# Attention scores as four products over 128 rows, with operands laid out in F2 and the mask joined in three parts

**Profile.** One profiled execution on the slowest core, in us unless ns is written; L12 is line 12 of the kernel. 1 busy time (PEld: TensorE's weight loads), 2 busy tenths in 40 slices (PEclk: granted clock), 3 DMA queues, 4 the chain that ended last, 5 costly groups with the idle time before them and its releaser, 6 DMA issues.

```text
span 755.6 us, 10540 instructions
## 1 busy us (share of the span) xinstructions
PE 740.0 (98%) x3724; PEld 642.6 (85%) x3724; DVE 391.4 (52%) x814; ACT 296.8 (39%) x469; POOL 401.3 (53%) x265
## 2 busy tenths in 40 slices
PE   9999999999989999999999999999999999999994
PEld 7999999997767788878888888888888888888883
DVE  6799994446359937792241423232232423232975
ACT  5663333434459833743233232232232332324312
POOL 2047887884568844365444544544544544445941
PEclk9999999999999999999999999999999999999998
DMA  8984455546310154934233233232232332324302
GB/s 322 416 318 134 117 140 139 139 113 182 77 1 1 16 209 112 382 121 141 84 112 111 83 111 106 88 111 99 96 111 90 104 111 87 108 83 167 112 28 84
DMA packets 36055, 97.58 MB, mean 129 GB/s; under 512 B 12150, under 2 KB 13943, under 8 KB 35510
## 3 DMA queue, kind: packets, MB, share of 16 engines
q1 hardware_dynamic: 26064, 92.42, 34.8%
q0 software_dynamic: 9616, 4.61, 4.4%
q10 hardware_dynamic: 342, 0.13, 0.1%
HBM read 89.59 MB, written 7.55 MB: 129 GB/s over the span
## 4 chain that ended last, share of the span: by engine, by line
PE 70%; DMA 10%; POOL 7%; DVE 7%; issue 4%; ACT 1%; SPq 0%; POOLq 0%; DVEq 0%; ACTq 0%
PE bank L1270 19%; PE bank L1272 18%; PE bank L1271 18%; DMA count_table<-found,place_at 7%; PE bank L1529 5%; PE bank L1526 4%; POOL count_table L552 3%; DVE junk L963 3%; DMA raw<-weights 3%; DVE w_lo L901 2%; POOL mask_table L528 2%; POOL late_table L540 2%; PE bank L1368 2%; PE bank L1292 1%; PE bank L1354 1%
## 5 line engine op out<-in xcount | busy, mean ns | idle before, releaser
L502 POOL TENSOR_TENSOR w_lo<-raw,w_hi 128x1024 fp32r<-128x1024 f32 x84 | 211.0, 2515 | 208.6 <-ACT w_hi L648 180.6
L648 ACT ACTIVATE w_hi<-raw 128x1024 fp32r<-128x1024 f32 x100 | 105.8, 1058 | 201.2 <-PE bank L1272 197.1
L1272 PE MATMUL bank<-w_hi,mean_lo 128*128 128x512 f32 x378 | 148.3, 392 | 0.0
L1271 PE MATMUL bank<-w_lo,mean_hi 128*128 128x512 f32 x378 | 148.2, 392 | 0.0
L1270 PE MATMUL bank<-w_hi,mean_hi 128*128 128x512 f32 x378 | 147.0, 389 | 0.0
L1210 DVE TENSOR_TENSOR bank<-bank,rcount 128x384 f32<-128x384 f32 x64 | 36.2, 566 | 194.0 <-PE bank L1529 193.8
L552 POOL DMA_INDIRECT count_table<-found,place_at x51 | 86.7, 1701 | 49.1 <-DMA count_table<-found,place_at 41.5
L1272 PEld LDWEIGHTS bank<-w_hi,mean_lo 128*128 128x128 f32 x378 | 70.9, 188 | 14.9
L1271 PEld LDWEIGHTS bank<-w_lo,mean_hi 128*128 128x128 f32 x378 | 70.9, 188 | 13.7
L1270 PEld LDWEIGHTS bank<-w_hi,mean_hi 128*128 128x128 f32 x378 | 71.0, 188 | 13.4
L901 DVE TENSOR_TENSOR w_lo<-raw,w_hi 128x1024 fp32r<-128x1024 f32 x51 | 62.3, 1222 | 12.4 <-ACT w_hi L648 6.5
(11 more groups left out here) (219 smaller groups left out, 1409.8 us busy)
## 6 DMA issues: line engine op xcount, KB each, us to landing
raw<-weights SPq DMA_DIRECT2D x137, 512.0 KB, 3.3
count_table<-nothing SPq DMA_DIRECT2D x8, 576.0 KB, 14.0
a_hi<-count_table SPq DMA_DIRECT2D x1, 4608.0 KB, 14.7
ahead<-weights SPq DMA_DIRECT2D x4, 512.0 KB, 11.7
keys_b<-key_row POOLq DMA_DIRECT2D x1, 1728.0 KB, 15.5
raw<-weights SPq DMA_DIRECT2D x6, 256.0 KB, 7.7
keys_a<-key_row POOLq DMA_DIRECT2D x1, 1536.0 KB, 10.8
x<-x_nat SPq DMA_DIRECT2D x1, 1536.0 KB, 6.8
```

Of the source, the lines that this page charges most:

```text
L502: g.tensor_tensor(w_lo[:, s], raw[:, s], w_hi[:, s], ALU.subtract).then_inc(lo_split, 1)
L648: a.activation(w_hi[:, s], raw[:, s], ACT.Copy).then_inc(hi_split, 1)
L1271: mm(dst, l_hi, r_lo, start=False, stop=False)
L1272: return mm(dst, l_lo, r_hi, start=False, stop=stop)
```

**Old kernel.**

| | before |
|---|---|
| median of 3 runs | 756.33 us |
| profiled execution: its time, its span | 757.29 us, 755.6 us |
| PE, DVE, ACT, POOL busy | 740.0, 391.4, 296.8, 401.3 us |
| granted TensorE clock, mean | 0.997 |
| stages on PE: V2 begins, first scores, last scores | 174.2, 182.5, 261.8 us |
| one unit of F2 on PE, interval | 4.16 us |
| GpSimd issues counts ahead of the heads at | 174.75, 180.07, 184.11, 190.20, 195.10, 198.46 us |
| and between the first steps' scalings at | 201.97, 205.47, 209.02 us |
| chain that ended last | PE 70%, DMA 10%, POOL 7%, DVE 7% |

**Computes.**

```python
# layer 0: attention over a graph
q = x @ wq.T + bq;  k = x @ wk.T + bk;  v = x @ wv.T + bv            # F1
q2 = heads(q @ wiq.T + biq);  k2 = heads(k @ wik.T + bik)            # F2
v2 = heads(v @ wiv.T + biv)                                          # V2
scores = einsum('hnd,hmd->hnm', q2, k2) / 8 + mask                   # mask: -inf, or a weight per edge type
x = layernorm(x + (softmax(scores) @ v2).merged() @ wo.T + bo)
# layer 1: eight relations, each a mean over edges (sum / count), times weight[r]; a gate
u = x @ root + bias + sum_r (mean of x over edges of type r) @ weight[r]
x = layernorm(x + tanh(u) * z + x * (1 - z));  z = concat(u, x) @ w_gate + b_gate
```

**Patch.** Before, a score step makes three products for each of two heads, on 64 of the 128 rows each; the two heads' products are issued in pairs. After, q's tile of a head holds the high part in one half of the partitions and the low part in the other, and k's tile holds the same part in both halves, so two products over 128 rows (with k's high part and with its low part) make one head's scores, four a step; the product of the two low parts is now included. ScalarE and VectorE write q's tiles and k's first four (p < 4) in halves of partitions while F2 runs. k's last four tiles are written plainly and laid by 32 copies on SyncE's queue. The semaphore of the scores counts heads instead of steps. The mask's two tables are joined by thirds, between the first logits. GpSimd sends five counts alone instead of six, and two more in the loop.

```diff
-ALONE = 6
+ALONE = 5
+COUNTS_IN_HEADS = tuple(g for g in range(24) if g % 2 or g >= 20)
 # SyncE, behind the weight loads up to unit 51
+            def lay_k(p):
+                for e in range(2):
+                    for low in range(2):
+                        twice, to = twice_at(p, e, low)
+                        for half in range(2):
+                            sp.dma_start(twice[rows_of(half), to].bitcast(F32),
+                                         k_part(p, low)[rows_of(e), :].bitcast(F32)).then_inc(laid[p - RING], 16)
+            sp.wait_ge(unit_done, U_V2)
+            lay_k(4)
+            lay_k(5)
+            sp.wait_ge(score_done, 2 * 4 * NT)
+            lay_k(6)
+            lay_k(7)
 # GpSimd
-                for _ in range(COUNTS_IN_V2[g_] if g_ < EARLY else g_ % 2):
+                for _ in range(COUNTS_IN_V2[g_] if g_ < EARLY else g_ in COUNTS_IN_HEADS):
 # ScalarE, F2 (VectorE's low parts follow the same scheme)
-                    a.activation(t2_hi[:, u * N:(u + 1) * N], bank[j % RING][:, 0:N], ACT.Identity,
-                                 bias=bias_col[:, u + U_F2:u + U_F2 + 1]).then_inc(f_hi, 1)
+            def take_half(to, u, e):
+                return a.activation(to, bank[u % RING][rows_of(e), 0:N], ACT.Identity, bias=bias_col[rows_of(e), u:u + 1])
...
+                for e in range(2):
+                    last = take_half(q_both[rows_of(e), (2 * j + e) * N:(2 * j + e + 1) * N], U_F2 + j, e)
...
+                if p < RING:
+                    for e in range(2):
+                        twice, to = twice_at(p, e, 0)
+                        for half in range(2):
+                            last = take_half(twice[rows_of(half), to], u, e)
+                else:
+                    last = a.activation(k_part(p, 0), bank[u % RING][:, 0:N], ACT.Identity, bias=bias_col[:, u:u + 1])
 # VectorE, behind F2
-            next_lo(U_V2 + RING)
-            next_lo(U_V2 + RING + 1)
-            logits(0)
-            logits(1)
-            sums(0)
+            join_mask(0)
+            logits(0)
+            join_mask(1)
+            logits(1)
+            join_mask(2)
+            sums(0)
+            next_lo(U_V2 + RING)
+            next_lo(U_V2 + RING + 1)
 # TensorE, scores(g)
-                for n, (l, r) in enumerate(((t2_hi, t2_hi), (t2_hi, t2_lo), (t2_lo, t2_hi))):
-                    for e in range(2):
-                        q = slice(DH * e, DH * (e + 1))
-                        last = mm(score_bank(g, e)[:, 0:N], l[q, sq], r[q, sk], start=n == 0, stop=n == 2)
-                last.then_inc(score_done, 1)
+                if t == 0 and p >= RING:
+                    pe.wait_ge(laid[p - RING], 128)
+                for e in range(2):
+                    q = (2 * p + e) * N + t * P
+                    for low in range(2):
+                        twice, k = twice_at(p, e, low)
+                        last = mm(score_bank(g, e)[:, 0:N], q_both[:, q:q + P], twice[:, k], start=low == 0, stop=low == 1)
+                    last.then_inc(score_done, 1)
```

More of the change, by code:

```diff
@@ L142, in build @@
         pt_lo = sb("pt_lo", 2 * NT * N, F32R, z1 + 6 * NT * N * 4)
-        o_hi = sb("o_hi", ACTS, F32R, z1b + ACTS * 4)
-        o_lo = sb("o_lo", ACTS, F32R, z1b + 2 * ACTS * 4)
+        o_at = z1b + ACTS * 4
+        o_hi = sb("o_hi", 2 * ACTS - N, F32R, o_at)
+        o_lo = sb("o_lo", 2 * ACTS - N, F32R, o_at + N * 4)
+        twice_c = sb("twice_c", ACTS, F32R, o_at)
         a_cnt = sb("a_cnt", R * NT * N, F32, z1)
@@ L161, in build @@
         keys = [sb("keys_a", KEY * P, F32, z2 + ACTS * 4), sb("keys_b", (EC - KEY) * P, F32, z2 + 3 * ACTS * 4)]
-        t2_hi = sb("t2_hi", 2 * ACTS, F32R, z2)
-        t2_lo = sb("t2_lo", 2 * ACTS, F32R, z2 + 2 * ACTS * 4)
+        q_both = sb("q_both", 2 * ACTS, F32R, z2)
+        twice_b = sb("twice_b", ACTS, F32R, z2 + 2 * ACTS * 4)
+        k_plain = sb("k_plain", ACTS, F32R, z2 + 3 * ACTS * 4)
         a_hi = sb("a_hi", R * NT * N, F32R, z2)
@@ L176, in build @@
         xt_lo = sb("xt_lo", ACTS, F32R, z3 + ACTS * 4)
+        twice_a = sb("twice_a", ACTS, F32R, z3 + ACTS * 4)
         v2_hi = sb("v2_hi", ACTS, F32R, z3)
@@ L272, in build @@
         v_ready = sem("v_ready")
+        laid = [sem(f"laid{j}") for j in range(RING)]
         score_done = sem("score_done")
@@ L382, in score_bank, with rows_of, k_part, twice_at @@
             return bank[(2 if g < NARROW or g % 2 else 0) + e]
+        def rows_of(half):
+            return slice(half * DH, (half + 1) * DH)
+        def k_part(p, low):
+            at = (2 * (p - RING) + low) * N
+            return k_plain[:, at:at + N]
+        def twice_at(p, e, low):
+            tile = (twice_a, twice_b, twice_c, twice_b)[p // 2]
+            at = (p % 2 * 4 + 2 * e + low) * N
+            return tile, slice(at, at + N)
+        def o_col(k):
+            return (k + KT // 2) % KT * 2 * N
         def logit_slot(n):
@@ L452, in _ @@
                     load(i * RING + j, j)
-            sp.wait_ge(score_done, PAIRED)
+            def lay_k(p):
[11 more added lines that the diff above has]
+            lay_k(7)
+            sp.wait_ge(score_done, 2 * PAIRED)
             sp.dma_start(x1[:, :], x_nat).then_inc(xres_loaded, 16)
@@ L704, in _ @@
                 split_next(2 * 2, j)
[L705 to L709, removed]
-                else:
[L711 to L714, removed]
-                    a.activation(t2_hi[:, u * N:(u + 1) * N], bank[j % RING][:, 0:N], ACT.Identity,
-                                 bias=bias_col[:, u + U_F2:u + U_F2 + 1]).then_inc(f_hi, 1)
-                    split_next(i * 2 + U_F2 // RING, j)
+            def take_half(to, u, e):
+                return a.activation(to, bank[u % RING][rows_of(e), 0:N], ACT.Identity, bias=bias_col[rows_of(e), u:u + 1])
+            act.wait_ge(mask_placed, len(EARLY_GROUPS))
+            act.wait_ge(late_placed, len(LATE_GROUPS))
+            act.wait_ge(count_placed, len(COUNT_GROUPS))
+            for j in range(KT):
+                act.wait_ge(unit_done, U_F2 + j + 1)
+                for e in range(2):
+                    last = take_half(q_both[rows_of(e), (2 * j + e) * N:(2 * j + e + 1) * N], U_F2 + j, e)
+                last.then_inc(f_hi, 1)
+                split_next(U_F2 // RING, j)
+            for p in range(KT):
+                u = U_F2 + KT + p
+                act.wait_ge(unit_done, u + 1)
+                if p < RING:
[3 more added lines that the diff above has]
+                            last = take_half(twice[rows_of(half), to], u, e)
+                else:
+                    last = a.activation(k_part(p, 0), bank[u % RING][:, 0:N], ACT.Identity, bias=bias_col[:, u:u + 1])
+                last.then_inc(f_hi, 1)
+                split_next(2 + U_F2 // RING, p)
             def take_v(t):
@@ L744, in take_o @@
                 act.wait_ge(pv_done, 2 * NT * (p + 1))
-                a.activation(o_hi[:, p * N:(p + 1) * N], bank[7][:, 0:N], ACT.Identity,
+                a.activation(o_hi[:, o_col(p):o_col(p) + N], bank[7][:, 0:N], ACT.Identity,
                              bias=bias_col[:, 5 * KT + p:5 * KT + p + 1]).then_inc(o_hi_made, 1)
@@ L952, in take_tile, with take_half_lo @@
                 v.wait_ge(f_hi, u + 1)
-                if u < U_F2:
-                    hi, lo = t1_hi[:, u * N:(u + 1) * N], t1_lo[:, u * N:(u + 1) * N]
-                else:
-                    hi, lo = (t2[:, (u - U_F2) * N:(u - U_F2 + 1) * N] for t2 in (t2_hi, t2_lo))
-                d.scalar_tensor_tensor(lo, bank[u % RING][:, 0:N], bias_col[:, u:u + 1], hi,
-                                       ALU.add, ALU.subtract).then_inc(f_lo, 1)
+                p = u - U_F2 - KT
+                if U_F2 <= u < U_F2 + KT:
+                    for e in range(2):
+                        s = slice((2 * (u - U_F2) + e) * N, (2 * (u - U_F2) + e + 1) * N)
+                        last = take_half_lo(q_both[rows_of(1 - e), s], u, e, q_both[rows_of(e), s])
+                elif 0 <= p < RING:
+                    for e in range(2):
+                        twice, hi = twice_at(p, e, 0)
+                        for half in range(2):
+                            last = take_half_lo(twice[rows_of(half), twice_at(p, e, 1)[1]], u, e, twice[rows_of(e), hi])
+                else:
+                    hi, lo = (t1[:, u * N:(u + 1) * N] for t1 in (t1_hi, t1_lo)) if u < U_F2 else \
+                        (k_part(p, low) for low in range(2))
+                    last = d.scalar_tensor_tensor(lo, bank[u % RING][:, 0:N], bias_col[:, u:u + 1], hi,
+                                                  ALU.add, ALU.subtract)
+                last.then_inc(f_lo, 1)
+            def take_half_lo(to, u, e, hi):
+                return d.scalar_tensor_tensor(to, bank[u % RING][rows_of(e), 0:N], bias_col[rows_of(e), u:u + 1], hi,
+                                              ALU.add, ALU.subtract)
             def find_same(row, key, to, n):
```

(39 more changed lines are left out.)

**Effect.** New time over old: 1.0101, so slower.

The change made the kernel slower: 763.06 us (median of six, 760.55 to 766.03) against 754.03 us of the kernel before beside it; the ratio is 1.0101, with a 95% interval of 1.0077 to 1.0124. The medians lie 9.0 us apart; the ratio puts the difference at 7.6 us (5.8 to 9.3). The profiled execution after took 766.03 us, its span is 764.3 us, 8.7 us more than before, and its mean granted TensorE clock 0.990 against 0.997.

What follows compares the result with a forecast made beforehand. TensorE, busy 98% of the span, was taken to set the end. The earlier release (2.2 us) and the loop behind V2 (1.1 us) summed to 3.3 us less: 753.0 us, range 750.3 to 755.8.

Steps and rivals of the forecast that it cites:

- One count fewer ahead of the heads brings the release of the second pair 3.5 us forward, worth 2.2 us.: TensorE's wait for probabilities GpSimd scales: release 3.5 us earlier, 2.2 us booked because laying copies should slow two or three counts.
- The wait of 2.5 us at the second pair goes.: TensorE's single wait for probabilities that GpSimd scales: most of its 2.5 us can go, V2's saving not added.
- Four full-height products save 0.22 us a step.: Score steps in V2: four products take 0.70 us where scores cost 0.92 us, saving 1.3 us over six steps.
- The loop keeps 0.1 us a step over 14 steps, since VectorE is the next limit: 1.1 us.: Loop behind V2: VectorE busy 17.24 of 18.00 us, so about 1.1 us is kept; the rest turns into waits.
- The wait ahead of the logits comes back as about 1 us and counts for nothing.: The 0.9 us logits wait goes; moved weight residues bring about 1 us back at the fourth step; nothing counted.
- F2's added halves cost nothing.: F2: up to three more 0.6 us operations on ScalarE and VectorE per k tile fit TensorE's 4.16 us per unit.
- Slower only if copies and VectorE stretch the counts by 6 us.: Serial counts: release 2.5 us later, loop gives 1.1 us back, 757.7 us; another microsecond lost, over 758.6; slower chance 0.07.

**Why the prediction was wrong.**

The prediction was 3.3 us less; the change took 9.0 us more than the kernel before (763.06 against 754.03 us, medians). The main cause is the chain of edge counts that GpSimd sends one after the other, each behind the one before. With the 29 late counts left out, the change costs 1.5 us (757.15 against 755.64 us). Moving the counts as the change does, in the kernel before and with nothing else changed, costs 4.8 us (759.71 against 754.93 us). A further 3 us or so appears only where counts and the rest of the change meet: with the counts at their old places the changed kernel takes 760.32 us, 3.2 us more than without the late counts, while the kernel before loses nothing by them (755.65 against 755.64 us).

The place is seen in TensorE's time from the last scores to the first transposes of x1, which are the rows behind the first row norm. In the profiled executions it is 43.3 us in the kernel before and in both kernels without the late counts, 50.4 us in the change, and 48.8 us in the kernel before with the counts alone moved.

The kernel before has this chain fitted closely into three places: the scaling of the second pair's probabilities, that of the last pair's, and the first row norm, which all stand behind counts in GpSimd's order. In the kernels run here, what TensorE saved ahead of one of them became a wait there, and a count taken out of one place delayed another: moving two counts behind the loop exchanged the wait of 4.1 us for the last pair for one of 5.0 us for the row norm; moving the third step's logits forward took away a wait of 2.2 us and brought waits of 7.8 us for probabilities; both together gave waits of 3.6 and 5.5 us. None was clearly faster than the change.

Point by point:

- *One count fewer ahead of the heads brings the release of the second pair 3.5 us forward, worth 2.2 us.* The first half was right: with the counts alone moved, the second pair was scaled by 219.69 instead of 223.38 us, 3.7 us earlier, and TensorE's wait went. The step that failed is the sum built on it: it booked 2.2 us where the count is taken away and put at nothing the places where the counts go. The two counts put behind steps 20 and 22 stand ahead of the last pair's scaling, and just then x, biases and weights are loaded: one count's transfer took 8.24 us instead of 3.2, the median of all counts. The kernel before has a transfer as long at nearly the same time (sent at 264.77 us, the next count at 272.83 us), but no further count between it and the scaling. The cost in the profiled execution was 4.1 us of waiting and 2.6 us of slow clock, which the sum did not price either; the move foretold at 2.2 us less took 4.8 us more by itself. Nor is it shown that the 2.2 us were there to be won: without any late count the kernel before was no faster, with an interval of 1.0 us less to 1.6 us more.
- *The wait of 2.5 us at the second pair goes.* It went: in the change GpSimd released the pair at 218.31 instead of 223.38 us, and TensorE reached it at 222.46 instead of 220.96. Not all of the earlier release is the count's doing, since the chain was 4.3 us ahead already where the second table of the mask is fetched.
- *Four full-height products save 0.22 us a step.* Right: from a step's transposes to the second product behind the scores it took 1.52 instead of 1.75 us. Two half-height products on different rows of the array had run at the same time before (the second and third pair of a step start 0.17 us apart, as full-height products do), so four replaced three, not six. The saving lies at the change of height: from the transposes to the first score product it took 0.57 instead of 0.75 us, and from the first product behind the scores to the second 0.17 instead of 0.28 us. The Trainium skill, "TensorE: Matmul & The Clock Gate", section "Part 3: Packing small matmuls — row/col tiling", says that products on different row groups overlap; the trace before agrees, with its 0.17 us from pair to pair.
- *The loop keeps 0.1 us a step over 14 steps, since VectorE is the next limit: 1.1 us.* 14 times 0.1 is 1.4, and 18 steps stand behind V2 (the stage that makes v2), so the sum was loose; its total came out, but not for its reason. Three settled steps take 7.97 or 7.98 us (scores at 233.59, 241.57, 249.54) against 7.98 or 8.00 us (234.76, 242.74, 250.74): the settled loop keeps next to nothing, and the saving stands as a wait of 0.5 us for VectorE's low parts every third step. Of the 1.1 us won behind V2 beside the 2.5 us wait, 0.9 us were won in the first steps.
- *The wait ahead of the logits comes back as about 1 us and counts for nothing.* Undersized in the profiled execution: it was 2.17 us. VectorE did three weight residues, 4.85 us together, ahead of the third step's logits, and the fourth step's scores wait for these. Behind the wait TensorE ran at its lower clock, its products 0.43 instead of 0.23 us apart, which cost another 1.6 us. Together these exceed what V2 gained: TensorE was 1.8 us further behind at the end of V2 than at its start. This part varies: with the two counts behind the loop or with the late counts left out, the same place waited 1.60 us at full clock, and V2 took 39.0 us against 39.4 in the kernel before. With the third step's logits moved forward it took 37.2 us, so the 1.3 us foretold for V2 are there when nothing waits.
- *F2's added halves cost nothing.* Right: V2 began 0.5 us later, and this came from the waits at the very start of F1.
- *Slower only if copies and VectorE stretch the counts by 6 us.* The chain was rightly named, its place and reason were not. Two counts ahead of the second pair were stretched (the next ones were sent 5.8 and 5.3 us behind them instead of 3.5), but only the second ran beside the copies: the first of these was issued at 199.78 us, and the first count, sent at 192.83, was followed at 198.65 us, beside two weight loads. In the change as it stands TensorE reached the second pair later still.

Not foretold at all: a pause of TensorE of 1.7 us near the start of the relations, with which 1.9 us are lost there.

**What to carry to other kernels.**

When an engine that is "off the path" works through a serial chain, list every instruction of another engine's path that stands behind a link of it in program order, and what the transfer queues carry at that moment; in this kernel moving a link from one place moved the wait to the next. A saving on the busiest engine is worth only what the next of these deadlines leaves, so test it with the chain taken out (here: 1.5 us of cost instead of 9.0) before tuning around it. Before booking the end of a wait as a gain, take its cause out of the old kernel as well: here that gained nothing. Price a wait of TensorE with the slow products behind it.

**What the runs showed of the hardware.**

- Whether a wait cost the clock did not go by its length alone. Behind waits of 2.17 us (V2 of the change) and 4.11 us products of 512 columns came 0.43 us apart, 1.2 GHz, for 3 to 6 us; behind 2.47 us in the kernel before, and 2.42 us at the same place with the logits moved forward, the granted clock stayed at 1.00. In the 10 us ahead of each of the four TensorE had been busy for 9.95 to 10.00 us. A pause of 1.95 us near the relations, in the kernel with the logits moved forward, was followed by a granted clock of 0.50; one of 1.89 us at the same place, with the two counts behind the loop as well, left it at 1.00. The Trainium skill, "TensorE: Matmul & The Clock Gate", section "HAM oscillation — how this bites in real kernels", warns that a wait between bursts can drop the clock so that the next burst starts slow; the trace agrees with it for 2.17 and 4.11 us and shows two waits between them that did not.
- The transfer of one column of counts took 3.2 us in the median of 51, and 8.24 us while the transfer engines were busy 0.97 of the time with x, biases and weights.
- In all six kernels with the changed scores TensorE paused 1.65 to 1.95 us at one product of the root's last unit, near the first edge sums, with no wait shown; in the three with the old scores it did not. The cause stays open: no run was made for it, and the profiles show no packet of an instruction queue within the pause.
